# Six local-attention and feed-forward layers: the feed-forward part in half sequences inside one attention pipeline

## The edit

The whole of the six layers becomes one pipeline of 192 attention steps. A feed-forward part is now a half sequence (`PART`, 256 columns), and one enters every two steps, three half sequences behind attention, spread over six steps. Even steps do the mean, the spread of 1/std and the product with W2, and add to the stream; odd steps do the variance and the product with W1, the Gelu gates and the product of the two halves. In odd steps ScalarE does the first exponents, then the three gates, then the copy of k, the squares and the second exponents. The feed-forward buffers are of their own (before, they shared those of attention), and its PSUM areas lie in `pt` and `px` beside those of attention. The weights of the next layer are loaded in thirds, rounded and split inside four steps around each change of layer; those of the first layer inside the first attention. The two table loads between Exp and Gelu are placed by the compiler. The host adds an unused seventh layer of zeros to three weight arrays, since the loads run one layer ahead.

The core of the diff, with constants and buffers, the common order of the steps, and the step on GpSimd, TensorE, ScalarE and VectorE in turn:

```diff
+PART = 2 * P
+PARTS = TPL // 2
...
+        xc = sb("xc", [P, PART])
+        lsq = sb("lsq", [P, PART])
+        xg = sb("xg", [P, PART])
+        xn = sb("xn", [P, PART])
+        gl = sb("gl", [P, FC, PART])
+        hh = sb("hh", [P, FC, PART])
...
+        def parts(i):
+            return [0 <= i - d < DEPTH * PARTS for d in (3, 4, 5)]
...
+        def pipeline(eng, step, finish, swaps):
+            for g in range(3):
+                for j in range(NT):
+                    step("first" if g == 0 else "loop", j, g, parts(g * 2 + j // 2), None)
+            if swaps:
+                with eng.Fori(3, B - 1) as g:
+                    sequence_steps(step, g, None)
+                sequence_steps(step, B - 1, "last")
+                with eng.Fori(1, DEPTH) as l:
+                    sequence_steps(step, l * B, "first")
+                    sequence_steps(step, l * B + 1, "second")
+                    with eng.Fori(2, B - 1) as b:
+                        sequence_steps(step, l * B + b, None)
+                    sequence_steps(step, l * B + (B - 1), "last")
             else:
...
+            def round_weights(l, c):
+                at = slice(c * INNER, (c + 1) * INNER)
+                act.wait_ge(w_load[c % 2], l * 16 + 16 if c == 1 else l * 32 + (32 if c == 2 else 16))
+                apart(act)
+                act.activation(w_hi[:, at], w_in[:, c % 2, :], ACT.Copy).then_inc(w_high, 1)
...
+            def ffn_step(even, f, centre, norm):
+                if even:
+                    if norm:
+                        shift(f - 1)
+                    if centre:
+                        square_centred(f)
+                elif centre:
+                    diagonals(f)
...
+            def attention_step(part, j, g, fed, role):
+                t = g * NT + j
+                has = live(part, j)
+                f = g * 2 + j // 2 - 3
+                if has[0]:
+                    for c in range(2):
                         pool.wait_ge(u_read, t * QC + c + 1)
-                        pool.tensor_tensor(r, r, tmp[:, c, :], ALU.add).then_inc(rope_done, 1)
-                    split_x(1 - j % 2, t + 1, l, next_tile(j, b))
+                        pool.tensor_tensor(rt[:, j % 2, c, :], rt[:, j % 2, c, :], tmp[:, c, :], ALU.add).then_inc(rope_done, 1)
+                l = g >> 3
+                if role == "last" and j == 3:
+                    split_weights(l + 1, 0)
+                    tables(l + 1, 0)
+                if role == "first" and j == 1:
+                    split_weights(l, 2)
+                if role == "second" and j == 3:
+                    split_up(l)
+                ffn_step(j % 2 == 0, f, fed[0], fed[1])
+                if has[0]:
+                    for c in range(2, QC):
+                        pool.wait_ge(u_read, t * QC + c + 1)
+                        pool.tensor_tensor(rt[:, j % 2, c, :], rt[:, j % 2, c, :], tmp[:, c, :], ALU.add).then_inc(rope_done, 1)
+                if role == "last" and j == 3:
+                    split_weights(l + 1, 1)
+                    tables(l + 1, 1)
+                if has[0]:
+                    split_x(1 - j % 2, t + 1, sequence(g + (j + 1) // NT, 0) + (j + 1) % NT * P)
                     pool.wait_ge(newton, (t + 1) * NEWTON)
                     for c in range(QC):
                         r = heads8(rt[:, j % 2, c, :])
                         pool.wait_ge(rope_done, t * QC + c + 1)
                         pool.tensor_tensor(r, r, per_head(rn[:, j % 2, c, :]), ALU.mult).then_inc(norm_done, 1)
...
+            def up(f):
+                pe.wait_ge(xn_split, f + 1)
+                for c in range(FC):
+                    m = FROWS[c]
+                    to = (pt[0:m, 0, :], pt[0:m, 1, :], px[0:m, 1, :])[c]
+                    for half in range(2):
+                        first = half * FF + c * P
+                        w_h, w_l = w1_hi[:, first:first + m], w1_lo[:, first:first + m]
+                        dst = to[:, half * PART:(half + 1) * PART]
+                        nc.tensor.matmul(dst, w_l, xn_hi[:, :], start=True, stop=False)
+                        nc.tensor.matmul(dst, w_h, xn_lo[:, :], start=False, stop=False)
+                        mm = nc.tensor.matmul(dst, w_h, xn_hi[:, :], start=False, stop=True)
+                    mm.then_inc(mm1_done, 1)
...
+            def ffn_step(even, f, pos, t, has, fed):
+                centre, norm, feed = fed
+                if (norm or feed or centre) and has[3]:
+                    pe.wait_ge(pt_evac, t - 2)
+                if even:
+                    if feed:
+                        down(f - 2)
+                    if norm:
+                        spread_rstd(f - 1)
+                    if centre:
+                        if t is None:
+                            pe.wait_ge(resid_done, f * 4 + 4)
+                        mean(pos)
+                else:
+                    if norm:
+                        if has[4]:
+                            pe.wait_ge(ot_evac, t - 3)
+                        up(f - 1)
+                    if centre:
+                        variance(f)
+            def attention_step(part, j, t, i, start, fed):
                 has = live(part, j)
...
+                even = j % 2 == 0
+                up_read = None if even or not fed[1] else f * FC - 1
+                after = None if not fed[0] else (xc_done, f + 1) if even else (lvar_read, f + 1)
...
+            def gate(f, c):
+                m = FROWS[c]
+                act.wait_ge(mm1_done, f * FC + c + 1)
+                apart(act)
+                to = (pt[0:m, 0, :], pt[0:m, 1, :], px[0:m, 1, :])[c]
+                act.activation(gl[0:m, c, :], to[:, PART:2 * PART], ACT.Gelu, bias=b1_s[0:m, FC + c:FC + c + 1])\
+                    .then_inc(gelu_done, 1)
...
+            def attention_step(part, j, g, fed, role):
+                t = g * NT + j
                 has = live(part, j)
                 at = [(j - d) % NT for d in range(5)]
+                even = j % 2 == 0
+                f = g * 2 + j // 2 - 4
+                if has[0] or j == 0:
+                    if j % 2 == 0:
+                        act.wait_ge(x_ready, g * 4 + j + 2)
+                    stage(j % 2, sequence(g, 0) + j * P)
                 if has[4]:
+                    if j == 0:
+                        act.wait_ge(wo_load, ((g - 1) >> 3) * 16 + 16)
                     act.wait_ge(ot_done, t - 3)
                     act.activation(oT[:, at[4] % 2, :, :].rearrange("p i (a t) -> p i a t", t=HALF), halves_of(pt), ACT.Copy)\
                         .then_inc(ot_evac, 1)
...
                         .then_inc(pt_evac, 1)
                 if has[0]:
                     square(j, t, part, (0, 1))
+                if role == "last" and j == 3:
+                    round_weights((g >> 3) + 1, 0)
+                early = part == "first" and j == 1
                 if has[2]:
                     exponents(at[2], t - 2, 0)
-                early = part == "first" and j == 1
+                if not even and fed[1]:
+                    for c in range(FC):
+                        gate(f, c)
                 if early:
                     square(j, t, part, (2, 3))
                 if has[1]:
                     turned(at[1], t - 1, (0, 1))
                 if has[0] and not early:
                     square(j, t, part, (2, 3))
+                if role == "last" and j == 3:
+                    round_weights((g >> 3) + 1, 1)
+                if role == "second" and j == 3:
+                    round_up(g >> 3)
+                if even and fed[1]:
+                    round_normed(f)
                 if has[2]:
                     exponents(at[2], t - 2, 1)
                 if has[1]:
                     turned(at[1], t - 1, (2, 3))
                 if has[1]:
                     if part != "first" or j > 1:
-                        act.wait_ge(vs_done[j % 2], copied(l * (TPL // 2) + b * 2 + (j - 2) // 2))
+                        act.wait_ge(vs_done[j % 2], copied(g * 2 + (j - 2) // 2))
                     act.wait_ge(vu_done, t * 2)
...
+            def ffn_head(even, f, g, h, pos, fed):
+                centre, norm, feed = fed
+                if even:
+                    if norm:
+                        dve.wait_ge(rb_done, f)
+                    if feed:
+                        dve.wait_ge(mm2_done, f - 1)
+                    if norm and h == 0:
+                        dve.wait_ge(ln_load, ((g - 2) >> 3) * 16 + 16)
+                    if norm:
+                        scale_centred(f - 1)
+                    if feed:
+                        add_stream(px[:, 1, PART:2 * PART], pos, PART, x_ready, bias=b2_s)
+                elif norm:
+                    if h == 0:
+                        dve.wait_ge(w2_load, ((g - 2) >> 3) * 16 + 16)
+                    for c in range(FC):
+                        hidden(f - 1, c)
...
+            def attention_step(part, j, g, fed, role):
```

(215 more changed lines are left out.)

378 lines of the change are left out of this document (138 added, 240 removed).

## The computation

```python
for i in range(6):                                   # DEPTH
    x = attn_layer(shift_tokens(x), Wqkv[i], q_scale[i], k_scale[i], Wo[i]) + x
    x = ffn_layer(shift_tokens(x), ln_g[i], ln_b[i], W1[i], b1[i], W2[i], b2[i]) + x

def attn_layer(x, Wqkv, qs, ksc, Wo):                # 16 heads of 64, windows of 32
    q, k, v = jnp.split(x @ Wqkv, 3, -1)             # then split into heads
    q, k = l2norm(q) * qs, l2norm(k) * ksc
    q = q * cos * scale + rotate_half(q) * sin * scale
    k = k * cos * inv + rotate_half(k) * sin * inv
    return local_attention(q, k, v) @ Wo             # each window sees itself and the one before

def ffn_layer(x, g, bln, W1, b1, W2, b2):            # inner width 341
    xn = (x - mu) / jnp.sqrt(var + 1e-05) * g + bln
    a, gate = jnp.split(xn @ W1 + b1, 2, -1)
    return a * jax.nn.gelu(gate, approximate=False) @ W2 + b2
```

## Where the time went without the edit

| | us |
|---|---|
| device time, median of 3 (lowest to highest) | 3407.84 (3404.86 to 3408.29) |
| profiled execution, its own time | 3402.39 |
| its span in the profile | 3400.6 |
| TensorE busy | 3093.2 (91%) |
| weight loads busy | 2351.1 (69%) |
| VectorE busy | 2746.3 (81%) |
| ScalarE busy | 2513.6 (74%) |
| GpSimd busy | 2168.7 (64%) |
| mean granted TensorE clock | 0.966 of full speed |

### Profiler output for the unedited kernel

How to read it: one execution, slowest core, us unless ns; L and a number is a source line. 1 busy time by engine, 2 the same in 40 slices (tenths; PEclk the granted TensorE clock), 3 DMA queues, 4 the chain that set the end, 5 groups by cost and what they waited for, 6 DMA issues and landing times. The chain is left out here.

```text
span 3400.6 us, 173512 instructions
## 1 busy us (share of the span) xinstructions
PE 3093.2 (91%) x70608; PEld 2351.1 (69%) x70608; DVE 2746.3 (81%) x5562; ACT 2513.6 (74%) x8465; POOL 2168.7 (64%) x2156
## 2 busy tenths in 40 slices
PE   6699998989999889999889999898999988999986
PEld 4477776667777657777657777656777765777763
DVE  4589996689998479999478999668999847999946
ACT  3488887378888358888548888737888836888842
POOL 1477775667776467777466777467777656777643
PEclk9799999999999999999899999999999999999987
DMA  2022221022222112222102222102222211222200
GB/s 69 10 58 63 57 60 52 27 56 64 56 60 61 37 38 65 56 60 60 56 17 62 60 57 63 48 27 64 56 62 58 58 35 46 56 62 58 59 26 25
DMA packets 109804, 175.40 MB, mean 52 GB/s; under 512 B 26160, under 2 KB 32432, under 8 KB 108848
## 3 DMA queue, kind: packets, MB, share of 16 engines
q1 hardware_dynamic: 109616, 172.88, 18.7%
HBM read 19.69 MB, written 2.10 MB: 6 GB/s over the span
## 5 line engine op out<-in xcount | busy, mean ns | idle before, releaser
L437 POOL TENSOR_TENSOR rt<-rt,tmp 128x512 f32<-128x512 f32 x768 | 971.5, 1286 | 181.4 <-DVE tmp L1035 181.3
L443 POOL TENSOR_TENSOR rt<-rt,rn 128x512 f32<-128x512 f32 x768 | 777.1, 1043 | 342.0 <-DVE rn L1065 309.5
L858 ACT ACTIVATE pr<-ps,mx 128x64 f32<-128x64 f32 x3072 | 927.5, 371 | 4.7 <-DVE mx L1071 4.3
L858 ACT ACTIVATION_READ_ACCUMULATOR pr<-ps,mx 128x1 f32 x3072 | 795.0, 266 | 0.0
L1034 DVE TENSOR_TENSOR rt<-pu,tab 128x512 f32<-128x512 f32 x768 | 526.5, 686 | 108.6 <-ACT sq L849 89.9
L600 PE MATMUL pu<-w_hi,x_lo 128*128 128x512 f32 x1152 | 534.6, 464 | 55.2 <-DVE tmp L1035 33.8
L849 ACT ACTIVATE sq<-pu 128x512 f32<-128x512 f32 x768 | 448.7, 626 | 162.3 <-PE pu L602 143.5
L1035 DVE TENSOR_TENSOR tmp<-pu,tab 128x512 f32<-128x512 f32 x768 | 522.4, 680 | 0.0
L1042 DVE TENSOR_REDUCE ss<-sq 128x16 f32<-128x1024 f32 x384 | 465.8, 1213 | 5.2
L602 PE MATMUL pu<-w_hi,x_hi 128*128 128x512 f32 x1152 | 466.1, 405 | 0.2 <-issue 0.2
L601 PE MATMUL pu<-w_lo,x_hi 128*128 128x512 f32 x1152 | 462.8, 402 | 0.0
(11 more groups left out here) (150 smaller groups left out, 5893.8 us busy)
## 6 DMA issues: line engine op xcount, KB each, us to landing
vw<-v SPq DMA_DIRECT2D x768, 64.0 KB, 2.0
vw<-v SPq DMA_DIRECT2D x384, 128.0 KB, 2.4
vwx<-v SPq DMA_DIRECT2D x384, 128.0 KB, 2.4
w_in<-wqkv SPq DMA_DIRECT2D x6, 1536.0 KB, 6.1
wo_s<-wo SPq DMA_DIRECT2D x6, 512.0 KB, 7.0
out<-x SPq DMA_DIRECT2D x8, 256.0 KB, 2.3
w_s<-w SPq DMA_DIRECT2D x6, 341.0 KB, 3.1
w_s<-w SPq DMA_DIRECT2D x6, 192.0 KB, 2.9
```

Source lines behind the costliest of these rows:

```text
L437: pool.tensor_tensor(r, r, tmp[:, c, :], ALU.add).then_inc(rope_done, 1)
L443: pool.tensor_tensor(r, r, per_head(rn[:, j % 2, c, :]), ALU.mult).then_inc(norm_done, 1)
L858: e = act.activation(pr[:, j % 2, c, par, :], ps[:, par, c * SLOTS:(c + 1) * SLOTS], ACT.Exp, bias=mx[:, j % 2, par, c:c + 1], accum_out=r ...
```

## Forecast, written ahead of the run

The prediction took a ring of dependences through ScalarE and TensorE to bound each step: 96 pairs of 33.1 us (3178), about 35 for weights and about 215 outside make 3428, predicted as 3430 us, 8 in 10 between 3330 and 3530.

## On the chip

Slower: a run takes 3.6% more time than it did.

| | us |
|---|---|
| changed kernel, median of 4 (lowest to highest) | 3527.55 (3525.99 to 3529.35) |
| kernel before, in the same rounds | 3406.35 (3400.83 to 3408.29) |
| ratio, with its 95% interval | 1.0359 (1.0341 to 1.0377) |
| span of the profiled execution | 3524.2 (before 3400.6) |

The change costs 121 us. The forecast of 3430 us had the direction, with a chance of 0.55 for it, and a range of 3330 to 3530 us that just holds the time; of the growth it saw only a fifth.

The account below looks back on a forecast made before the run.

Parts of the forecast that it names:

- a ring: Attention step: ScalarE's order oT, pT, squares, exponents, kT, squares, exponents, qT, then 1.0 us waiting for TensorE; anything inserted lengthens it.
- even steps: Even attention steps: TensorE's added work ahead of the output projection delays kT, and rounding costs more, giving 15.3 us.
- its two terms: Additions to the even step: kT comes 1.7 us later, and rounding the normed half costs 0.35 us more.
- the odd step: Odd attention steps: two table loads of 1.28 us, three Gelus of about 0.4, kT waiting about 1: +4.8, 17.8 us.
- The terms outside the pairs: Time beyond the 96 pairs of steps: about 35 us for weights plus about 215 us outside.
- The 35 us for the weights: Weights of five layers rounded, split and tabled inside steps, claimed to add about 35 us.
- The 215: Time outside: 160 us today, minus 15 for earlier first weights, plus 70 for one drain and last half sequences.
- 744 us saved: Drain, feed-forward phase and refill between layers: about 124 us per layer that the change can remove.
- The rival that the forecast named: Return load to Exp runs in kT's 1 us gap, weight work hides in idle time: 3330 us; chance of faster 0.36.

## Afterwards

### Why the forecast had the direction right and the size wrong

A step is the time from one oT to the next; oT, kT and qT are ScalarE's copies of the transposed attention output, k and q out of PSUM.

**The main cause.** The single pipeline removes 681 us of drain, feed-forward phase and refill, but makes 96 pairs of steps 7.63 us longer each (34.07 us against 26.44), 732 us, and the start, the end and the changes of weights take 72 us more. Most of the growth is in odd steps, 18.88 us against 13.2, and it lies in ScalarE's serial order. The changes of table between Exp and Gelu cost 268 us: with Identity in place of Gelu the kernel took 3259.29 us. The place of the gates behind the first exponents costs 141 us, more than the whole loss: with the gates ahead of them, and as many table loads, it took 3386.07 us, 0.9955 (0.9939 to 0.9972) of the kernel before.

**Right: a step is bounded by a ring, not by one engine.** The forecast said that whatever stands between oT and qT on ScalarE lengthens the step. Replacing two thirds of the product with W1 in odd steps by 2.75 us of throwaway matmuls, 1.3 us more work for TensorE in all, left the odd step at 18.87 us; taking two table loads away shortened it by 2.84 us. Work that fills a wait of the ring is the exception: with the gates first, the same instructions take 17.50 us.

**Right in substance: even steps.** Forecast 15.3 us, measured 15.19. There the ring passes through TensorE: with two thirds of the product with W2 left out the even step fell to 14.33 us. The forecast had kT 1.7 us later and 0.35 us for rounding; the trace has 1.60 (3.91 us from the first exponent to kT, 2.31 before) and 0.30. But on its base of 13.0 us its two terms make 15.05 and not 15.3, and the base was 0.2 us too low: the close number is in part luck.

**Wrong: the odd step, forecast at 17.8 us, measured at 18.88.** That is the step that failed; 96 x 1.08 = 104 us, and the even steps gave 11 back, so that the pairs came to 3271 us and not 3178. The forecast added 4.8 us to a base of 13.0: two bare load durations (2.56), three gates (1.2) and a wait of 1.0. The loads (1.28 us each) and the gates (1.19 us) were sized right. The base was too low: the traces give 13.13 and 13.31 in turn. The wait of kT was 1.21 us and not 1.0. And what a load does to its neighbours was put at nothing: from the first exponent to the load behind the exponents there are 2.48 us where kT followed in 2.31 before, and from the squares to the load 1.29 us where the exponents followed in 0.95. These are 0.9 of the 1.08 us; the rest is small shifts ahead of the first squares and of the next oT. With its neighbours a change of table on the serial chain cost about 1.42 us (2.84 for two, from the run with Identity gates) and not 1.28. The Trainium skill, "ScalarE: Activation LUTs", section "What ACT_TABLE_LOAD costs", gives 1283 ns for the load, which the trace has exactly, and 1380 ns of drain beside it, 2.66 us a switch. By that two switches would be 5.3 us, an estimate; here they were 2.84, and the measurement decides.

**The terms outside the pairs: right in sum, in part by luck.** Forecast 215 + 35 = 250 us, measured 253. The 35 us for the weights are borne out: the steps around the five changes of layer were 28 us longer than the others. The 215 started from 160 us outside six layers of 540 us; by the measured 536.5 us a layer it was 182, and the growth from there was smaller than forecast.

**Why a miss of 93 us in 3178 mattered so much.** The forecast was the small difference of large sums: by its own figures 744 us saved (6 x 124) against 682 us of longer steps (96 x 7.1) and 90 us at the start, the end and the changes of weights. Measured, they are 681, 732 and 72. An error of 3% in the length of a pair was four times the forecast effect of 22 us. The direction had been given a chance of 0.55 only.

**The rival that the forecast named** (the return load runs in the gap while kT waits) did not come true: the load stands right before the second exponents, behind kT and the squares, and ScalarE idled through the gap with the wrong table. The Trainium skill says in "ScalarE: Activation LUTs", section "Table-load gate — why the first call is slow", that the compiler places the load right before the ACTIVATE that needs it; the trace agrees, with kT at 538.77 us, the load at 540.99 and the exponents right behind it. Putting the gates first filled the gap in another way: the load then stood in front of exponents that themselves filled the gap.

### What to carry to other kernels

When work is threaded into an in-order pipeline, price a step by walking the ring of dependences through every engine and look for the wait that the new work opens; then put work that nothing is waiting for behind the work that starts a round trip. Here the gates start such a trip (VectorE's product, TensorE's transposes, kT), and starting it 2.2 us earlier (gates at 5.04 us into the step instead of 7.26) was worth 141 us. Whether a PSUM area of its own for the product with W1 would remove the trip altogether was not tried. Where the forecast is a small difference of two large sums, measure the base step and the period of a layer over several repetitions before adding anything to them.

### What the runs showed of the hardware that was not expected

- Less work made the kernel slower: 12 matmuls fewer per odd step, and it took 3606.18 instead of 3527.55 us, since TensorE idled for 3.03 us per odd step in place of 1.61, and in many of them its granted clock then went from 1.00 to 0.50 (1.2 GHz): 85 times between 200 and 3300 us, against 14 in the changed kernel, there beside waits of 1.6 to 2.7 us. Throwaway matmuls in the hole brought it to 3518.22 us and 7 falls. The Trainium skill, "TensorE: Matmul & The Clock Gate", section "What's actually happening", says that "the default state is throttled, and activity releases the throttle"; these runs agree.
- With 24 throwaway matmuls in TensorE's loop of two steps, 12 more than the changed kernel has there, the instruction queue moved 7.23 MB instead of 0.72, and TensorE stood still for about 7 us in every second pass, 328 us in 44 waits. The Trainium skill, "Runtime: NRT & Kernel Launch", section "Instruction fetch mechanics", tells of a small instruction memory refilled in blocks and of a stall when a branch goes to code that is not in it. The trace fits that, with ten times the bytes on that queue; no run varied the length of the loop further.
